# Where ScalarE takes the silu stage of the next sequence in a state-space mixer: chunk 5 or chunk 6

## The chip, the core and the metric

One core of one Trainium2 chip. The metric is the device time of one launch, in microseconds, as a median over runs; lower is better. The engines are called PE (TensorE), DVE (VectorE), ACT (ScalarE), POOL (GpSimd) and SP (SyncE) in the rows.

## The reference

Input x is (8, 1024, 128) in fp32: 8 sequences of 1024 tokens. Three layers run over it:

```
x = x + 0.5 * moe(layernorm(x))        # 8 experts, top 2 of them per token
x = x + mixer(layernorm(x))            # state-space layer
x = x + 0.5 * moe(layernorm(x))
```

Only the mixer is touched. It projects each token to z (256), xBC (512) and 4 raw time steps, and then:

```
xBC = silu(causal_conv4(xBC))          # xs (256), B (128), C (128)
dt  = softplus(dt_raw + bias); decay = exp(-exp(A_log) * dt)
h   = h * decay + (dt * xs) B^T        # per token, 4 heads of 64 x 128
y   = C h + D * xs
y   = rms(y * silu(z)) * norm_w
out = rms(y @ W_out) + x
```

## The kernel before, in words

The mixer works through 64 chunks of 128 tokens, t = 8b + c, with b the sequence (0 to 7) and c the chunk in it (0 to 7). Each engine has an order written out by hand, a loop over t, and semaphores join the orders.

For a chunk, TensorE's `front(t)` turns the tokens of xs and B into `b_tok` (L1191; with c = 0 two small products of `da` follow, L1195 and L1196), multiplies B and C (L1199) and sums the masked log decays (L1202). It waits for `s_si`, the silus of its sequence, ahead of L1191, and for `s_dm`, ScalarE's masks of this chunk, ahead of L1202. ScalarE's `front(t)` copies the tokens (L1356), with c = 0 takes the exponentials of the chunk decays (L1360), and then the decays (L1363). VectorE's `mix` makes the mixing matrices from these. `mid(t)` on TensorE makes y and the state update (L1221, L1225, L1227), VectorE's `after_mid(t)` reads them and writes y, TensorE's `turn_y` turns y (L1238), ScalarE's `y_copy` copies it (L1369) and squares y (L1374), TensorE's `project` multiplies by W_out (L1246), and ScalarE's `out_copy` copies the product and squares it (L1380, L1383). y copy and projection of chunk t - 1 are done in the loop step of t.

The next sequence is prepared beside this one. Convolutions (L1151, 12 products of 512 columns each) run on TensorE for sequences b + 1 and b + 2, in two alternating banks; `conv_copy` on ScalarE empties a bank (L1319) and the convolution two later waits for that. `zdt` and `z_copy` do the same for z and dt (L1162, L1324). In chunk 4 ScalarE takes `dt_exp`, VectorE ends dt in chunk 5. In chunk 5 also `turn(b + 2)`, `x_high`, `x_low` and an early convolution of sequence b + 2 run, the last at the very end of TensorE's step. In chunks 6 and 7 ScalarE brings the residual rows of b + 2 up to date (`norms.plus`, L227).

`silus(b + 1)` waits for the convolution copies, the z copies and the raw dt of sequence b + 1. It runs four silus of 128 x 1024 (L1331), then releases `s_si`, and one of 128 x 2048 for z (L1333), which releases `s_sz`, waited for by VectorE in `after_mid` of sequence b + 1. Silu and exp need different function tables, so a table load (ACT_TABLE_LOAD) stands ahead of the first silu and of the first exp behind it.

`mask(t + 2)` writes the masked log decays of the chunk after next (L1345, four products). In chunk 6 that is chunk 0 of the next sequence. The router work of the second mixture layer also rides in this loop, for TensorE and VectorE in chunks 3 to 7 (L566, L579, L634, L636); at L634 TensorE needs the bank that VectorE's `g_masked` (L1498) frees.

In the last sequences (b = 6 and 7) there is no sequence b + 2, so the early convolution, the convolution copies of chunks 6 and 7 and the residual rows are absent. From t = 54 on `mid(t)` stands ahead of `turn_y(t - 1)` in TensorE's step.

Of the kernel before, what the change touches and what calls it, by code (L numbers as in the profile page):

```python
# [101 lines left out]
def build(nc, io, out):  # L102
    ctx = ExitStack()
    with ctx:
# [880 lines left out]
        def mixer(tmp, r, s_w2, setup, first_rows, kept, stored, gates1):  # L985
# [91 lines left out]
            def turned_y(t):  # L1077
                return b_up[:, INNER:] if t < FREE else b_acc[t % 2][:, 0:INNER]

            def since(t, b, stage):  # L1080
                return t - (CT * (b + 1) + stage)
# [10 lines left out]
            with nc.Block(no_gpsimd_drain=True) as block:  # L1092
# [213 lines left out]
                def _(act):  # L1306
                    def x_high(b):
                        for h in range(2):
                            act.wait_ge(s_z, CT * b)
                            act.wait_ge(s_cv, 8 * b)  # L1310
                            turned.high(act, b, h, b_acc[h][:])

                    def conv_copy(b, g):
                        n = 8 * b + g
                        k, h = groups[g]
                        act.wait_ge(s_cv, n + 1)
                        if b >= 2:
                            act.wait_ge(s_mid, CT * (b - 2) + 4 * h + 4)
                        nc.scalar.activation(cT[b % 2][k][:, 512 * h:512 * (h + 1)], b_acc[n % 2][:], ACT.Identity,  # L1319
                                             bias=conv_b[:, k:k + 1]).then_inc(s_ce, 1)  # L1320

                    def z_copy(b, c):
                        act.wait_ge(s_z, CT * b + c + 1)
                        nc.scalar.activation(zr[b % 2][:, c, :], b_z[:, 0:ZW], ACT.Copy).then_inc(s_zc, 1)  # L1324

                    def silus(b):
                        act.wait_ge(s_ce, 8 * b + 8)
                        act.wait_ge(s_zc, CT * b + CT)
                        act.wait_ge(s_d0, b + 1)
                        for k in (2, 3, 0, 1):  # L1330
                            last = nc.scalar.activation(cT[b % 2][k][:], cT[b % 2][k][:], ACT.Silu)  # L1331
                        last.then_inc(s_si, 1)
                        nc.scalar.activation(zr[b % 2][:, :, 0:INNER], zr[b % 2][:, :, 0:INNER], ACT.Silu).then_inc(s_sz, 1)  # L1333

                    def dt_exp(b):
                        act.wait_ge(s_d0, b + 1)
                        nc.scalar.activation(e2[:], e1[:], ACT.Exp, scale=-1.0).then_inc(s_d1, 1)

                    def mask(t):
                        b, c = divmod(t, CT)  # L1340
                        act.wait_ge(s_da, b + 1)
                        if t >= 2:
                            act.wait_ge(s_sg, t - 1)
                        for h in range(HEADS):
                            last = nc.scalar.activation(dam[t % 2][:, h, :], upto[:], ACT.Copy, scale=da[b % 2][:, c, h:h + 1])  # L1345
                        last.then_inc(s_dm, 1)

                    def front(t):
                        i = t % 2
                        b, c = divmod(t, CT)  # L1350
                        act.wait_ge(s_tk, t + 1)
                        if t >= 2:
                            act.wait_ge(s_mid, t - 1)
                            act.wait_ge(s_xd, t - 1)
                        n = INNER + STATE
                        nc.scalar.activation(tok[i][:, 0:n], b_tok[:, 0:n], ACT.Copy).then_inc(s_tc, 1)  # L1356
                        if c == 0:
                            if b >= 2:
                                act.wait_ge(s_y, CT * (b - 1))
                            nc.scalar.activation(exs[b % 2][:].rearrange("p k c h -> p (k c h)"),  # L1360
                                                 b_tok[:, n:n + 2 * CT * HEADS], ACT.Exp)
                        act.wait_ge(s_sg, t + 1)
                        nc.scalar.activation(seg[i][:].rearrange("p h i -> p (h i)"), b_seg[:], ACT.Exp).then_inc(s_eg, 1)  # L1363

                    def y_copy(t):
                        act.wait_ge(s_yt, t + 1)
                        if t >= 1:
                            act.wait_ge(s_o, t)
                        nc.scalar.activation(yT[:], turned_y(t), ACT.Copy).then_inc(s_yc, 1)  # L1369
                        if t % CT == 0 and t >= 2 * CT:  # L1370
                            act.wait_ge(s_x2, t // CT - 1)
                        if t >= 1:
                            act.wait_ge(s_q1, t)
                        nc.scalar.activation(junk[:], y[t % 2][:].rearrange("p h d -> p (h d)"), ACT.Square,  # L1374
                                             accum_out=ssq[t // CT % 2][:, t % CT:t % CT + 1]).then_inc(s_q1, 1)

                    def out_copy(t):
                        b, c = divmod(t, CT)
                        act.wait_ge(s_o, t + 1)
                        nc.scalar.activation(ob[b % 2][:, c, :], b_z[:, 0:D], ACT.Copy)  # L1380
                        if t >= 1:
                            act.wait_ge(s_q2, t)
                        nc.scalar.activation(junk2[:], b_z[:, 0:D], ACT.Square,  # L1383
                                             accum_out=ssq2[b % 2][:, c:c + 1]).then_inc(s_q2, 1)
# [21 lines left out]
                    for t in range(TILES):  # L1406
                        b, c = divmod(t, CT)
                        more = b + 1 < B
                        if t + 1 < TILES:
                            front(t + 1)  # L1410
                        if c == 5:
                            y_copy(t - 1)
                            if b + 2 < B:
                                x_high(b + 2)
                        if t + 2 < TILES:
                            mask(t + 2)
                        if t >= 1 and c != 5:
                            y_copy(t - 1)
                        if more and c < ZSTEPS:
                            z_copy(b + 1, 2 * c)  # L1420
                        for ahead, g in CONVS[c]:
                            if b + ahead < B:
                                conv_copy(b + ahead, g)
                        if more and c == 5:
                            silus(b + 1)
                        if t >= 1:
                            out_copy(t - 1)
                        if more and c < ZSTEPS:
                            z_copy(b + 1, 2 * c + 1)
                        for q in range(ROUTED):  # L1430
                            h = since(t, q, TURN)
                            if h in (0, 1):
                                act.wait_ge(r.s_tr, KS * q + 2 * h + 2)
                                for n in range(2):
                                    r.xT_copy(act, KS * q + 2 * h + n, b_g[:, n * 2 * P:(n + 1) * 2 * P])
                            half = since(t, q, NORM)
                            if half in (0, 1):
                                act.wait_ge(s_fac, q + 3)
                                for n in (2 * half, 2 * half + 1):
                                    r.normed(act, KS * q + n, CT * q, rstd3[:, 2 * CT:], shift2[:, CT:])  # L1440
                        if more and c == 4:
                            dt_exp(b + 1)
                        if b + 2 < B and c in (3, 4):
                            act.wait_ge(s_fac, b + 1)
                            norms.act(act, b + 2, c - 3, rstd3[:, CT:2 * CT], shift2[:, 0:CT])
                        if b + 2 < B and c in (6, 7):
                            norms.plus(act, b + 2, c - 6, rstd_one[:], shift2[:, 0:CT])
# [668 lines left out]
```

## Time and profile before

| | |
|---|---|
| median of 3 runs | 1161.41 us (1161.07 to 1163.27) |
| the profiled execution: its own time | 1160.49 us |
| its span, first to last instruction | 1158.7 us |
| mean granted TensorE clock | 0.963 |
| busy: PE, PEld, DVE, ACT, POOL | 88%, 74%, 69%, 60%, 50% |
| token copy of chunk 0 to the last y copy of the mixer | about 340 to 866 us |

The rows further down come from this one execution. Times in a row of the timeline are the start in us from the span's start and the duration; a bracket is the idle time of that engine just ahead of the instruction and what ended it. Instructions of one engine can overlap by some 0.1 us in the rows, so start to start is the better measure of what one takes. "xN" merges N equal instructions.

### The profile page before, as it was taken

To read this page: it belongs to the slowest core of one execution; us is meant where nothing else is said; L and a number is where in the kernel's file an instruction comes from. 1 tells how busy PE (TensorE), PEld (TensorE's weight loads), DVE (VectorE), ACT (ScalarE), POOL (GpSimd) and SP (SyncE) were. 2 spreads that over 40 slices of the span, in tenths; PEclk is the share of its full clock that TensorE was granted. 3 is DMA by queue.
4 is the path that set the end of the run, shared out by engine and by line. 5 is a ranking of instruction groups with operands and counts; after the bars stand their busy time and mean duration, and the time that the engine had idled before them with its cause. 6 is when DMAs were issued, how large, how long until landed. Compare 5 with 4: busy or idle time off the path is not lost. (4 is left out here: it accounts for less than half of the span.)

```text
span 1158.7 us, 22989 instructions
## 1 busy us (share of the span) xinstructions
PE 1020.9 (88%) x6280; PEld 863.0 (74%) x6280; DVE 801.7 (69%) x2481; ACT 698.7 (60%) x1804; POOL 580.3 (50%) x885
## 2 busy tenths in 40 slices
PE   2899999999989899999999989997678999999940
PEld 1778988888868687777878767786457888888840
DVE  5883757677447679687868888677977664767652
ACT  3646444445487868678697877968555554444420
POOL 1777677462233233322323236561470667777775
PEclk9999999999999999899999999999998999999975
DMA  9845575553300000000000001010332344555542
GB/s 287 271 134 170 184 221 159 159 154 105 114 24 19 15 19 15 19 15 15 19 15 19 14 16 37 30 37 4 132 137 60 122 128 136 146 160 156 155 116 71
DMA packets 132263, 110.31 MB, mean 95 GB/s; under 512 B 15664, under 2 KB 116784, under 8 KB 132016
## 3 DMA queue, kind: packets, MB, share of 16 engines
q1 hardware_dynamic: 112288, 66.35, 19.1%
q0 software_dynamic: 16384, 33.59, 9.9%
q10 hardware_dynamic: 3472, 8.93, 2.1%
q8 instruction: 58, 0.95, 0.4%
q14 instruction: 61, 0.50, 0.1%
HBM read 51.40 MB, written 57.41 MB: 94 GB/s over the span
## 5 line engine op out<-in xcount | busy, mean ns | idle before, releaser
L724 POOL DMA_INDIRECT x_dispatched<-xn_sb,row x256 | 251.7, 983 | 147.6 <-DVE row L671 61.5
L450 POOL DMA_INDIRECT f_y_in<-y_dispatched,row x160 | 151.5, 947 | 78.3 <-POOL cleared L421 42.4
L1099 POOL TENSOR_TENSOR x_skip<-tok,d_skip 128x256 f32<-128x256 f32 x64 | 43.9, 686 | 279.6 <-DVE y L1537 160.5
L450 POOL DMA_INDIRECT y_in<-y_dispatched,row x96 | 97.5, 1015 | 67.0 <-ACT shared L1319 40.3
L1151 PE MATMUL bank<-xT_high,wc_high 128*128 128x512 f32 x256 | 123.7, 483 | 5.7 <-DVE xT_low L261 3.0
L864 ACT ACTIVATE e_sg<-banks 128x512 f32<-128x512 f32 x80 | 47.0, 588 | 113.9 <-PE banks L836 113.9
L864 ACT ACTIVATE f_sg<-banks 128x512 f32<-128x512 f32 x80 | 46.9, 586 | 109.4 <-PE banks L836 107.0
L884 DVE TENSOR_TENSOR f_hf<-f_sg,banks 128x512 f32<-128x512 f32 x80 | 53.9, 674 | 77.1 <-ACT f_sg L864 70.7
L1151 PE MATMUL bank<-xT_low,wc_high 128*128 128x512 f32 x256 | 102.2, 399 | 0.0
L1151 PE MATMUL bank<-xT_high,wc_low 128*128 128x512 f32 x256 | 101.5, 396 | 0.0
L884 DVE TENSOR_TENSOR e_hf<-e_sg,banks 128x512 f32<-128x512 f32 x80 | 54.0, 674 | 67.3 <-ACT e_sg L864 66.4
L856 PE MATMUL bank<-shared,f_hT 128*128 x624 | 82.9, 276 | 0.0
L856 PE MATMUL bank<-shared,e_hT 128*128 x624 | 82.8, 276 | 0.0
L1345 ACT ACTIVATE da_masked<-upto,da 128x128 f32<-128x128 f32 x256 | 81.1, 393 | 0.0
L856 PEld LDWEIGHTS bank<-shared,f_hT 128*128 128x128 f32 x624 | 75.9, 192 | 0.5 <-issue 0.5
L856 PEld LDWEIGHTS bank<-shared,e_hT 128*128 128x128 f32 x624 | 75.9, 192 | 0.1
L1225 PEld LDWEIGHTS bank<-x_dt,mix 128*128 128x128 f32 x512 | 70.5, 201 | 5.2 <-DVE y L1532 1.6
L1246 PE MATMUL banks<-w_out,yT 128*128 128x128 f32 x256 | 44.3, 298 | 30.4 <-ACT yT L1369 30.2
L834 PE MATMUL banks<-shared,f_xh 128*128 x156 | 69.2, 443 | 1.3 <-issue 1.3
L1246 PEld LDWEIGHTS banks<-w_out,yT 128*128 128x128 f32 x256 | 37.3, 198 | 43.9 <-ACT yT L1369 39.1
L1202 PE MATMUL banks<-da_masked,after 128*128 128x512 f32 x128 | 68.2, 615 | 1.7 <-ACT da_masked L1345 1.7
L834 PE MATMUL banks<-shared,e_xh 128*128 x156 | 69.2, 444 | 0.2 <-issue 0.2
(288 smaller groups left out, 2890.4 us busy)
## 6 DMA issues: line engine op xcount, KB each, us to landing
f_xr<-x_dispatched SPq DMA_DIRECT2D x76, 128.0 KB
y_dispatched<-f_yr SPq DMA_DIRECT2D x76, 128.0 KB
kept_xr<-x_dispatched SPq DMA_DIRECT2D x76, 128.0 KB, 2.2
y_dispatched<-e_yr SPq DMA_DIRECT2D x76, 128.0 KB, 1.9
w_split<-shared ACTq DMA_DIRECT2D x8, 640.0 KB
shared<-w_split SPq DMA_DIRECT2D x8, 640.0 KB, 5.5
x_sb<-in_x_dram SPq DMA_DIRECT2D x8, 512.0 KB, 8.7
x_dispatched<-xn_sb,row POOLq DMA_INDIRECT x256, 2.4
```

What stands on the lines that cost most here:

```text
L450: nc.gpsimd.indirect_dma_start(out=self.y_in[n % 4][k][:], out_offset=None, in_=self.rows[t], in_offset=bass.IndirectOffsetOnAxis(ap=row[k ...
L724: nc.gpsimd.indirect_dma_start(out=xd_dram[g.x_home], in_=xn_sb[:, t, :], in_offset=None, out_offset=bass.IndirectOffsetOnAxis(ap=row[k][: ...
L834: pe.matmul(to, high, w[:, 0:2 * H], start=True, stop=False)
L856: last = pe.matmul(to, self.hT[i % 2][:, 2 * u + c, :], w[:, at:at + D].bitcast(fp32), start=(c == 0), stop=(c == 1))
L864: nc.scalar.activation(self.sg[i % 2][:, 0:n, :], b_gu[i % 2][:].rearrange("p (u f) -> p u f", u=2)[:, 0:n, 0:H], ACT.Silu).then_inc(self. ...
L884: nc.vector.tensor_tensor(self.hf[i % 2][:, 0:n, :], self.sg[i % 2][:, 0:n, :], b_gu[i % 2][:].rearrange("p (u f) -> p u f", u=2)[:, 0:n, ...
L1099: nc.gpsimd.tensor_tensor(xsd[t % 2][:], tok[t % 2][:, 0:INNER].rearrange("p (h d) -> p h d", d=HD), bc(d_skip[:].unsqueeze(2), [P, HEADS, ...
L1151: last = pe.matmul(acc[:], wc[w][:, tap, k * P:(k + 1) * P], xTb[x][:, at:at + 512], start=(tap == 0 and i == 0), stop=(tap == CONV_K - 1 ...
L1202: pe.matmul(b_seg[:], after[:], dam[t % 2][:].rearrange("p h i -> p (h i)"), start=True, stop=True).then_inc(s_sg, 1)
L1225: pe.matmul(b_y[:, h * HD:(h + 1) * HD], mm[i][:, h, :], xdt[i][:, h, :], start=True, stop=True)
L1246: last = pe.matmul(b_z[:, 0:D], yT[:, k * P:(k + 1) * P], w_out[:, k, :], start=(k == 0), stop=(k == 1))
L1345: last = nc.scalar.activation(dam[t % 2][:, h, :], upto[:], ACT.Copy, scale=da[b % 2][:, c, h:h + 1])
```

## The change

In chunk 6 of a sequence that has a next one, ScalarE takes the copy of the turned y right behind its `front(t + 1)`, then the silu stage of the next sequence, then the mask of chunk t + 2. In chunk 5 the silu stage is gone. The last seven of the eight silu stages (sequences 1 to 7) move so; that of sequence 0 is taken ahead of the loop and stays.

```diff
--- before.py
+++ after.py
@@ -1412,17 +1412,18 @@
                             y_copy(t - 1)
                             if b + 2 < B:
                                 x_high(b + 2)
+                        if more and c == 6:
+                            y_copy(t - 1)
+                            silus(b + 1)
                         if t + 2 < TILES:
                             mask(t + 2)
-                        if t >= 1 and c != 5:
+                        if t >= 1 and c != 5 and not (more and c == 6):
                             y_copy(t - 1)
                         if more and c < ZSTEPS:
                             z_copy(b + 1, 2 * c)
                         for ahead, g in CONVS[c]:
                             if b + ahead < B:
                                 conv_copy(b + ahead, g)
-                        if more and c == 5:
-                            silus(b + 1)
                         if t >= 1:
                             out_copy(t - 1)
```

## Rows read from the trace of the kernel before

**Rows 1.** The page, busy time of each engine.

```profile
PE 1020.9 (88%) x6280; PEld 863.0 (74%) x6280; DVE 801.7 (69%) x2481; ACT 698.7 (60%) x1804; POOL 580.3 (50%) x885
```

**Rows 2.** Waits of PE, 380 to 810 us: total us, times, longest.

```profile
PE banks L1246 <- ACT yT L1369: 25.4, 18, 4.5
```

**Rows 3.** Timeline of PE, sequence 4: projection in chunk 6, front of chunk 7.

```profile
670.10 0.71 PE L1246 MATMUL banks<-w_out,yT 128*128 128x128 f32 x4 [2.19 <-ACT yT L1369]
...
672.41 0.49 PE L1191 MATMUL banks<-ident,shared 128*128 128x128 f32 x3
```

**Rows 4.** Timeline of ACT, sequence 2: chunks 5, 6 and the start of 7.

```profile
523.82 1.27 ACT L1345 ACTIVATE da_masked<-upto,da 128x128 f32<-128x128 f32 x4
525.11 1.28 ACT L1331 ACT_TABLE_LOAD   x1
526.40 3.90 ACT L1331 ACTIVATE shared<-shared 128x1024 f32<-128x1024 f32 x4
...
532.01 0.26 ACT L1380 ACTIVATE out_rows<-banks 128x128 f32<-128x128 f32 x1
...
532.42 0.48 ACT L1356 ACTIVATE tok<-banks 128x384 f32<-128x384 f32 x1
532.92 1.28 ACT L1363 ACT_TABLE_LOAD   x1
534.22 0.60 ACT L1363 ACTIVATE decay<-banks 128x512 f32<-128x512 f32 x1
...
535.88 0.37 ACT L1369 ACTIVATE yT<-bank 128x256 f32<-128x256 f32 x1
...
536.54 1.25 ACT L1319 ACTIVATE shared<-bank,conv_b 128x512 f32<-128x512 f32 x2
...
538.09 1.65 ACT L227 ACTIVATE x_sb<-x_sb,factor_shift,factor_rstd_and_one 128x128 f32<-128x128 f32 x4
...
541.53 0.22 ACT L1360 ACTIVATE chunk_decay<-banks 128x64 f32<-128x64 f32 x1
```

**Rows 5.** Timeline of PE, sequence 2 in chunk 6, and sequence 6.

```profile
529.51 0.49 PE L1191 MATMUL banks<-ident,shared 128*128 128x128 f32 x3
...
532.33 0.38 PE L1238 MATMUL bank<-ident,y 128*128 128x128 f32 x2
...
536.30 1.10 PE L1246 MATMUL banks<-w_out,yT 128*128 128x128 f32 x4 [2.19 <-ACT yT L1369]
...
800.95 0.38 PE L1238 MATMUL bank<-ident,y 128*128 128x128 f32 x2
```

**Rows 6.** Windows F:G: length, busy PE, PEld, DVE, ACT, POOL, clock, DMA share, GB/s.

```profile
392.30:410.43 18.13, 15.05 (x63) 12.03 (x62) 10.61 (x35) 14.13 (x35) 5.64 (x6) 0.81 0.04 11
458.09:477.37 19.28, 16.20 (x63) 12.60 (x62) 11.47 (x39) 14.23 (x35) 5.47 (x6) 0.73 0.06 15
529.51:545.12 15.61, 13.42 (x64) 10.68 (x63) 8.65 (x31) 13.24 (x34) 4.79 (x6) 0.89 0.04 11
598.75:611.20 12.45, 11.78 (x63) 9.16 (x62) 7.36 (x24) 11.60 (x33) 4.76 (x6) 1.00 0.05 12
663.31:677.31 14.00, 11.81 (x63) 9.16 (x62) 10.75 (x35) 13.13 (x34) 4.83 (x6) 1.00 0.05 11
734.34:749.98 15.64, 13.43 (x64) 10.67 (x62) 7.85 (x26) 13.24 (x34) 6.72 (x8) 0.89 0.05 17
797.11:815.29 18.18, 10.85 (x69) 8.23 (x68) 14.81 (x52) 12.34 (x29) 1.46 (x2) 0.91 0.01 1
```

**Rows 7.** Timeline of PE, sequence 4, chunk 7.

```profile
680.28 0.26 PE L634 MATMUL banks<-r_selb,before_bf 128*128 128x192 bf16 x1 [2.36 <-DVE g_masked L1498]
```

**Rows 8.** Windows after two idle spells, and ahead of F in sequence 3.

```profile
536.40:539.90 3.50, 3.50 (x15) 3.32 (x16) 0.00 (x0) 3.34 (x11) 0.00 (x0) 0.51 0.09 23
670.10:673.50 3.40, 3.40 (x26) 3.25 (x27) 2.87 (x9) 3.40 (x12) 0.07 (x1) 1.00 0.11 24
...
594.50:597.90 3.40, 3.40 (x9) 2.66 (x10) 3.02 (x13) 3.40 (x4) 0.00 (x0) 0.50 0.00 0
```

## The prediction, made before the changed kernel was run

> **What bounds the kernel now.** I read the page's busy shares first, then the waits of TensorE in the mixer, then the sequence 2 hand-over instruction by instruction, and last a table of the same stretch in all seven hand-overs. TensorE is busy for 88% of the span [rows 1], so a microsecond that it stands still is a microsecond of the total unless something else would have stopped it. Between 380 and 810 us the one large reason it stands still is L1246, the output projection, waiting for ScalarE's copy of the turned y: 25.4 us in 18 places, the longest 4.5 [rows 2]. Typical is the row at 670.10: 2.19 us idle ahead of the projection in chunk 6 of sequence 4 [rows 3]. ScalarE makes it wait: in chunk 5 the silu stage stands ahead of the next chunk's token copy and decays, and these stand ahead of the y copy [rows 4].
>
> I call F the start of TensorE's `front(8b+7)`, its first work of chunk 6 (L1191 at 529.51 for b = 2 [rows 5]), and G the start of the projection in chunk 7 (545.12 for b = 2). The table of rows 6 runs from F to G for b = 0 to 6. Everything that the change touches lies in it, as the y copies and silus of before and after all release work ahead of G.
>
> **The change part by part.** No instruction is added or dropped, and the moved step issues no DMA, so SP and POOL are passed by nothing. The table loads stay too: silu's load ahead of the stage, exp's load at the first exponential after it, which is the chunk decays of chunk 7 (L1360) instead of the decays of chunk 6 (L1363). What moves is when ScalarE's 6.90 us (load 525.11 to the out copy at 532.01 [rows 4]) stands in the way.
>
> *Part 1, what leaves chunk 5.* After the mask ScalarE would go on at 525.1 with the out copy (0.41, by 532.01 to 532.42 [rows 4]) and then want the tokens of chunk 7, which TensorE turns only from F = 529.51 [rows 5]. TensorE is at work on an early convolution until then, so F doesn't move. ScalarE therefore idles about 4 us where it now works: this is the price of the change, and nothing hides it if ScalarE's list is what sets G.
>
> *Part 2, chunk 6, from F.* Tokens and decays follow TensorE, and the turned y(8b+5) is there 0.38 after L1238 at 532.33 [rows 5]: the y copy starts at F + 3.25, so the projection starts by F + 4.6, after a convolution and with no wait. From then on ScalarE is the chain, with start-to-start times of rows 4: y copy and squares 0.66 (535.88 to 536.54), the silu stage 6.90, the mask 1.27, two convolution copies and the out copy 1.55 (536.54 to 538.09), the residual rows 1.55 (1.65 less some 0.1 overlap), the token copy 0.50 (532.42 to 532.92), exp's table load 1.30, chunk decays about 0.12 more (0.22 less the overlap), decays and mask 1.66 (534.22 to 535.88), then 0.42 from the y copy to the projection (535.88 to 536.30 [rows 4, 5]). Sum: 3.25 + 0.66 + 6.90 + 1.27 + 1.55 + 1.55 + 0.50 + 1.30 + 0.12 + 1.66 + 0.42 = 19.2 us from F to G.
>
> *Part 3, what TensorE does inside these 19.2 us.* Projection and the middle products take 2.3 (670.10 to 672.41 [rows 3]), so it reaches `front(8b+8)` at F + 7 and waits for the four silus (load 1.29 + 3.90 after F + 3.91, so F + 9.1): 2 us idle. It then turns the tokens and waits for the mask of 8b+8, which is behind the z silu, until F + 12.1: 2 us more. Behind these in its queue are a convolution (which also needs the bank that the first convolution copy frees, at F + 12.7), the turn of y and the projection. The convolution ends by F + 16, and it waits again till 19.2. VectorE gets decays and products of chunk 6 sooner than now and is not the bound, except below.
>
> *Part 4, against the time it takes now.* The intervals F to G of before are 18.13, 19.28, 15.61, 12.45, 14.00, 15.64, 18.18 [rows 6]. For b = 0 to 3 and 5 the loss is 19.2 less these: +1.1, -0.1, +3.6, +6.7, +3.6. For b = 4 it is 5.2, but today TensorE waits 2.36 for VectorE right after G, at 680.28 [rows 7], and that wait will be over: +2.8. Sequence 6 has no convolutions and no residual rows in these chunks. TensorE turns y there at 800.95 [rows 5], behind the middle products; the copy begins at 801.4, and 0.66 + 6.90 + 1.27 + 0.41 + 0.50 + 1.30 + 0.12 + 1.66 + 0.42 = 13.2 puts G at 814.6 against 815.29: -0.7. The sum is **+17.0 us**. After G the order is as before and TensorE sets the pace, so nothing gives this back. The 6.7 of b = 3 is the least sure: its F is late because TensorE ran at the lower clock just before (594.50 to 597.90 at 0.50 [rows 8]); with a full-clock F it would be about 1.7 less.
>
> *Part 5, the clock, a cost that the trace bounds from both sides.* After idle time of 2.19 us the granted clock was 0.51 for 3.50 us in one hand-over (1.2 GHz of 2.4) and 1.00 in another [rows 8]; at worst, in sequence 1, it was 0.73 on the mean of 19.28 us [rows 6], 5.2 us lost. So the price of one idle spell is 0, 1.7 or up to 5.2 us. Some of it already stands in the intervals of before. With the change TensorE has three idle spells in 12 us, and a slow stretch after the first two is covered (convolution at half pace still ends near F + 18.9). One that begins at the third falls on the projection and the middle products and is on the path. I take 1.7 in half of seven places, **+6**, because the two rows nearest to such an idle are one of each kind; the ends are 0 and +36 (5.2 in each).
>
> A rule here speaks against the change more strongly: by the Trainium skill, TensorE: Matmul & The Clock Gate, What's actually happening, the throttled state is the default and activity releases it. Taken strictly, each third spell would bring the slow stretch and the clock term would be +12 instead of +6. The row at 670.10 with 1.00 behind it [rows 8] is why I stay with half.
>
> Another page would change Part 2: the Trainium skill, ScalarE: Activation LUTs, What ACT_TABLE_LOAD costs, puts a switch at 1.28 plus a drain of 1.38, which would make F to G about 22.0 and the sum 19 larger. In rows 4 the loads take 1.28 and the next instruction starts 0.01 to 0.02 later, so the trace does not agree and the sum leaves the drain out.
>
> **Sum.** 17 + 6 = 23 over the profiled execution's own 1160.5 is 1183.5; its median of three runs is 0.9 higher, so **1184 us**.
>
> **The rivals.**
> - *Faster: the y copy comes first and nothing takes its place.* The wait at L1246 is real and the y copy does move ahead of the silu stage. If the tail of chunk 6 (mask, convolution copies, tokens) found cover, the whole 25.4 us would be the bound of the gain [rows 2]: 1136 at best. It decides at F to G: there is a gain where that interval is now over 19.2, and the rows say so in one case of seven, by 0.1, and by -0.7 in sequence 6. For it to win, ScalarE would need TensorE's `front` some 3 us sooner.
> - *No change.* The silu stage is only passed from one wait to another: that would need F to come about 2.4 us sooner (17 / 7) than 529.51. Against it: TensorE is solid with matmuls before F. About 1161.
> - *Milder.* The clock costs nothing and b = 3 and 5 lose less, since slow stretches in before (0.89 and 0.73 in rows 6) don't return: +3 to +9, 1164 to 1170.
> - *The clock takes more.* Each hand-over gets a slow stretch on the path, and two get a long one: 17 + 7 x 1.7 + 2 x 3.5 = +36, so 1197 to 1198. For it: the first two sequences, with means of 0.81 and 0.73 [rows 6], show that long ones occur. With 5.2 in each it would be +53, 1214.
> - *The change doesn't do what it says.* It can't be dropped: ScalarE runs in program order, and rows 4 show its instructions in just that order.
>
> **How the numbers follow.** Forecast 0.66; more clock 0.19; milder 0.06; no change 0.04; faster 0.05. A measurement of this kernel tells about 0.2% (2.3 us) from no change, so slower is 0.66 + 0.19 + 0.06 = 0.91, same 0.04, faster 0.05. The range: low end 17 with b = 3 less 1.7, no clock term, and 0.8 less in each of the other six, for a sum of eleven start-to-start times that is a little long: +10.5, with the median 0.9 above the profiled execution, so 1171 to 1172; I take 1171. High end: the rival with more clock, 1198.
>
> **What would show it.** Right: L1331's table load comes right behind the squares of chunk 6 (4 us later in the chain), ScalarE idle for about 4 us ahead of the token copy L1356 of chunk 7 with PE L1191 as releaser; no wait at L1246 in chunk 6; instead TensorE waits for silu L1331 at L1191, for L1345 at L1202 and, in chunk 7, at L1246; seven intervals F to G near 19 to 21, and exp's table load at L1360 in place of L1363. Wrong: if F moves, if G stays within 16 us of F, if those waits are short, or if the granted clock dips are no more than in before.

## The result and the profile after

The changed kernel takes 1181.89 us (median of 10 runs, 1179.43 to 1184.33); the kernel before took 1164.26 us in the runs beside it (median of 10, 1159.04 to 1169.46). The ratio is 1.0155, 95% interval 1.0132 to 1.0178: slower by 15 to 21 us. The profiled execution of the changed kernel took 1182.57 us with a span of 1180.9, 22.1 more than the span of before. The medians differ by 17.6 us; the two executions differ by more, as that of before was among its faster ones.

The page's busy line, to be held against [rows 1], has the same number of instructions on every engine. TensorE is busy for 10.5 us more, at a mean clock of 0.951 where it was 0.963.

```profile
PE 1031.4 (87%) x6280; PEld 866.3 (73%) x6280; DVE 804.1 (68%) x2481; ACT 699.1 (59%) x1804; POOL 580.9 (49%) x885
```

Windows over the mixer show where the time went. The first of each pair begins with TensorE's `front(0)`. The second begins 12.24 us behind the last `front`, which is 866.00 in the trace of before and 886.84 in that of after. Columns: stretch, length, busy us (and instructions) of PE, PEld, DVE, ACT and POOL, granted clock, DMA share, GB/s. First before, then after.

```profile
339.59:866.00 526.41, 474.25 (x2662) 380.76 (x2662) 404.86 (x1277) 398.55 (x1130) 203.83 (x221) 0.97 0.10 31
866.00:1158.70 292.70, 241.35 (x1638) 213.29 (x1638) 178.76 (x494) 121.86 (x274) 187.48 (x326) 0.91 0.44 124
```

```profile
340.90:886.84 545.94, 483.28 (x2667) 382.75 (x2665) 407.20 (x1277) 398.12 (x1131) 205.46 (x222) 0.95 0.10 30
886.84:1180.86 294.02, 242.31 (x1636) 213.88 (x1635) 178.61 (x494) 121.42 (x271) 186.56 (x325) 0.91 0.44 124
```

The mixer is 19.5 us longer. The 1.3 us ahead of it and the 1.3 us behind it are in stages that the change doesn't touch.

The waits of TensorE, 380 to 840 us (total, times, longest), answer to [rows 2]:

```profile
PE banks L1191 <- ACT shared L1331: 19.7, 7, 4.9
PE banks L1246 <- ACT yT L1369: 13.5, 18, 1.4
PE banks L1202 <- ACT da_masked L1345: 9.0, 7, 1.8
```

The wait at the projection falls to 13.5 us (before, it is 25.4 up to 810 us and 25.9 up to the end of the last hand-over), but two new ones appear, each seven times: on the silus and on the mask. Those of ScalarE in the same stretch show the price itself, idle time ahead of the token copy, which was 12.4 us in all before:

```profile
ACT tok L1356 <- PE banks L1191: 29.2, 8, 4.5
```

ScalarE's timeline in the hand-over of sequence 2, to be held against [rows 4]:

```profile
526.62 0.22 ACT L1383 ACTIVATION_READ_ACCUMULATOR squares<-banks 128x1 f32 x1
531.35 0.49 ACT L1356 ACTIVATE tok<-banks 128x384 f32<-128x384 f32 x1 [4.51 <-PE banks L1191]
532.43 0.60 ACT L1363 ACTIVATE decay<-banks 128x512 f32<-128x512 f32 x1 [0.59 <-PE banks L1202]
534.06 0.38 ACT L1369 ACTIVATE yT<-bank 128x256 f32<-128x256 f32 x1 [1.03 <-PE bank L1238]
...
534.86 1.28 ACT L1331 ACT_TABLE_LOAD   x1
536.15 3.90 ACT L1331 ACTIVATE shared<-shared 128x1024 f32<-128x1024 f32 x4
539.95 1.90 ACT L1333 ACTIVATE shared<-shared 128x2048 f32<-128x2048 f32 x1
541.75 1.26 ACT L1345 ACTIVATE da_masked<-upto,da 128x128 f32<-128x128 f32 x4
542.92 1.24 ACT L1319 ACTIVATE shared<-bank,conv_b 128x512 f32<-128x512 f32 x2
...
544.47 1.65 ACT L227 ACTIVATE x_sb<-x_sb,factor_shift,factor_rstd_and_one 128x128 f32<-128x128 f32 x4
546.00 0.48 ACT L1356 ACTIVATE tok<-banks 128x384 f32<-128x384 f32 x1
546.50 1.28 ACT L1360 ACT_TABLE_LOAD   x1
...
549.56 0.37 ACT L1369 ACTIVATE yT<-bank 128x256 f32<-128x256 f32 x1
```

ScalarE has nothing to do from 526.8 to 531.35, where it used to run silus. From the y copy of chunk 6 at 534.06 on it never stops until that of chunk 7 at 549.56, 15.50 us later. TensorE in the same stretch, to be held against [rows 5]:

```profile
530.82 0.49 PE L1191 MATMUL banks<-ident,shared 128*128 128x128 f32 x3
...
535.26 0.60 PE L1246 MATMUL banks<-w_out,yT 128*128 128x128 f32 x4
...
540.10 0.55 PE L1191 MATMUL banks<-ident,shared 128*128 128x128 f32 x3 [2.48 <-ACT shared L1331]
...
543.07 2.08 PE L1202 MATMUL banks<-da_masked,after 128*128 128x512 f32 x2 [1.75 <-ACT da_masked L1345]
...
549.99 0.71 PE L1246 MATMUL banks<-w_out,yT 128*128 128x128 f32 x4 [1.43 <-ACT yT L1369]
```

The first projection (535.26) has no bracket: it does go at once, 4.4 us behind F = 530.82. The stops are those at 540.10, 543.07 and 549.99 = G. Sequences 0 to 5 all have the first two; the third is between 0.54 and 1.43 us in five of them and absent in sequence 1, where TensorE gets there just as the y copy ends. The windows from F to G for all seven hand-overs, in the place of [rows 6]:

```profile
392.46:411.63 19.17, 14.61 (x63) 10.46 (x61) 10.85 (x35) 16.96 (x34) 5.52 (x6) 0.82 0.04 11
459.42:478.58 19.16, 14.93 (x63) 10.80 (x61) 11.71 (x39) 16.96 (x34) 5.52 (x6) 0.82 0.04 12
530.82:549.99 19.17, 13.51 (x64) 9.73 (x62) 10.36 (x34) 16.96 (x34) 5.52 (x6) 0.91 0.04 12
602.21:621.37 19.16, 14.61 (x63) 10.67 (x62) 10.29 (x34) 16.96 (x34) 5.75 (x6) 0.82 0.04 11
673.59:692.76 19.17, 14.75 (x63) 10.82 (x61) 14.87 (x47) 16.96 (x34) 5.52 (x6) 0.82 0.05 12
747.32:766.48 19.16, 14.54 (x63) 10.42 (x61) 8.35 (x26) 16.96 (x34) 7.50 (x8) 0.82 0.05 17
813.71:834.77 21.06, 14.08 (x69) 10.49 (x68) 14.89 (x53) 14.38 (x28) 1.46 (x2) 0.68 0.00 1
```

Six of the seven are 19.16 or 19.17 us, with ScalarE busy for the same 16.96 each time and the clock anywhere from 0.82 to 0.91. An interval that repeats to 0.01 us while TensorE's clock varies isn't TensorE's: it is ScalarE's list. From one y copy to the next that list takes 15.50 or 15.51 us in all six, with no idle time in it. Before, the same six ranged from 12.45 to 19.28 [rows 6].

### The profile page after: what moved, and what is told of

Read it like the earlier page. It is cut to its first block and busy times, and to the rows that moved or that the text cites. A ratio compares the mean times of both kernels' runs of the same rounds, so it can differ in the third digit from the quotient of the medians.

```text
span 1180.9 us, 22989 instructions
## 1 busy us (share of the span) xinstructions
PE 1031.4 (87%) x6280; PEld 866.3 (73%) x6280; DVE 804.1 (68%) x2481; ACT 699.1 (59%) x1804; POOL 580.9 (49%) x885
## 5 line engine op out<-in xcount | busy, mean ns | idle before, releaser
L1151 PE MATMUL bank<-xT_high,wc_high 128*128 128x512 f32 x256 | 128.1, 500 | 5.7 <-DVE xT_low L261 3.0
L1202 PE MATMUL banks<-da_masked,after 128*128 128x512 f32 x128 | 73.4, 658 | 9.6 <-ACT da_masked L1345 9.6
L1151 PEld LDWEIGHTS bank<-xT_high,wc_high 128*128 128x128 f32 x256 | 50.7, 198 | 27.6 <-issue 16.5
L1225 PE MATMUL bank<-x_dt,mix 128*128 128x64 f32 x512 | 66.1, 273 | 0.8 <-DVE y L1533 0.8
```

The costliest lines, as they stand in the source:

```text
L1151: last = pe.matmul(acc[:], wc[w][:, tap, k * P:(k + 1) * P], xTb[x][:, at:at + 512], start=(tap == 0 and i == 0), stop=(tap == CONV_K - 1 ...
L1202: pe.matmul(b_seg[:], after[:], dam[t % 2][:].rearrange("p h i -> p (h i)"), start=True, stop=True).then_inc(s_sg, 1)
L1225: pe.matmul(b_y[:, h * HD:(h + 1) * HD], mm[i][:, h, :], xdt[i][:, h, :], start=True, stop=True)
```

## The experiments

Each ran beside the kernel before, on the same chip; medians and ratios are against that. All diffs are in ScalarE's loop unless another engine is named. Where the silus are said to be in chunk 5, they stand as in the kernel before.

**1. The silu stage one chunk later, but ahead of the front.** It tells apart "a chunk later" and "behind the front".

```diff
+                        if more and c == 6:
+                            silus(b + 1)
                         if t + 1 < TILES:
                             front(t + 1)
...
-                        if more and c == 5:
-                            silus(b + 1)
```

> The silu stage is in chunk 6, one chunk later in the list, but ahead of that chunk's front instead of behind its decays and y copy; only the out copy of chunk 5 (0.4 us) changes sides. Theory: ScalarE has no idle time ahead of the stage, so the time is that of the kernel before, ratio 0.997 to 1.003. Rival (being a chunk later costs, since the silus are released later): near the changed kernel, 1.01 and more.

1160.83 us against 1161.39, ratio 0.9993 (0.9966 to 1.0019): no change. The stage starts at 525.76 in sequence 2, right behind the squares of the out copy. So neither the chunk in which it stands nor the later release of the silus costs anything; its place behind the front does, since the front waits for TensorE.

**2. The front sooner.** The changed kernel, with TensorE's early convolution taken out of the end of chunk 5 and done in chunk 6, which brings F forward.

```diff
-            EARLY = (2, 0)
+            EARLY = None
...
-                        if c == 5 and b + 2 < B:
-                            conv(b + 2, EARLY[1])
```

> The changed kernel, and TensorE's early convolution (2.9 us) leaves the end of chunk 5 for chunk 6, so that F comes 2.9 us sooner in six sequences. Theory: G stays 19.2 us behind F and most of 6 x 2.9 = 17 us comes back, so about the kernel before: ratio 0.998 to 1.006 against it, the wait for the token copy in ScalarE 1.5 us instead of 4.5. Rival (the chain hangs on TensorE's own amount of work between F and G): G - F grows to 22 and the ratio stays at 1.013 to 1.02.

1177.16 us against 1161.39, ratio 1.0144 (1.0091 to 1.0197). Against the theory's 1.006 this is a miss. The windows F to G of the first four sequences say why:

```profile
389.40:409.11 19.71, 16.43 (x76) 12.09 (x74) 14.20 (x44) 17.50 (x38) 5.56 (x7) 0.91 0.05 14
453.19:472.92 19.73, 16.49 (x76) 12.37 (x74) 15.10 (x48) 17.51 (x38) 5.58 (x7) 0.91 0.06 15
522.27:544.79 22.52, 18.18 (x76) 13.38 (x75) 12.64 (x43) 16.97 (x34) 5.58 (x6) 0.85 0.04 10
594.12:616.67 22.55, 18.23 (x77) 13.24 (x76) 12.63 (x43) 16.97 (x34) 5.59 (x6) 0.85 0.04 9
```

In sequences 0 and 1 the interval is nearly what it was although 2.8 us of convolution moved into it, and from one `front(8b + 1)` to the next these sequences take 63.2 and 63.8 us instead of 66.5 and 67.0: 3 us each come back, as the theory has it. From sequence 2 on, router work (L579) stood between the products of chunk 5 and the convolution. With the convolution gone, TensorE stops right behind F for VectorE's router logits, and its clock is low afterwards (0.85 over the interval). Its stop, and ScalarE's two y copies of sequence 3 (L1367 in this kernel):

```profile
596.10 0.49 PE L1199 MATMUL banks<-shared 128*128 128x128 f32 x2 [1.46 <-DVE r_logit L587]
...
600.73 0.38 ACT L1367 ACTIVATE yT<-bank 128x256 f32<-128x256 f32 x1 [1.85 <-PE bank L1238]
...
616.25 0.37 ACT L1367 ACTIVATE yT<-bank 128x256 f32<-128x256 f32 x1
```

In sequence 5 the interval is 19.84 again. So in sequences 2 to 4 the gain was used up by a new stop on VectorE and by half-speed products ahead of the y copy: it starts at F + 6.6 where it started at F + 3.2. From there to the y copy of chunk 7 it is 15.52 us, without idle time, as in the changed kernel. The rival's numbers came out in these three sequences (F to G of 22.5, ratio 1.014), but not its mechanism: the list behind the y copy has its length whatever TensorE has to do meanwhile. What the theory had wrong is that the list would begin 3.24 us behind any F.

**3. The order inside the chain.** The changed kernel with mask and convolution copies ahead of the silu stage.

```diff
                         if more and c == 6:
                             y_copy(t - 1)
-                            silus(b + 1)
...
                                 conv_copy(b + ahead, g)
+                        if more and c == 6:
+                            silus(b + 1)
```

> The changed kernel with mask and convolution copies ahead of the silu stage in chunk 6 instead of behind it. Theory (G is F plus the sum of ScalarE's list, whatever its order): F to G stays 19.1 to 19.4 us and the ratio to the kernel before stays at 1.013 to 1.018; the stop at L1191 grows by 2.4 us and the one at L1202 vanishes. Rival (the second stop, on the mask at L1202, costs by itself): F to G shrinks by 1.5 us or more, ratio 1.005 or less.

1182.83 us against 1160.76, ratio 1.0191 (1.0156 to 1.0225). The stops of TensorE on silus and mask are now one:

```profile
PE banks L1191 <- ACT shared L1331: 36.0, 7, 6.1
```

The intervals F to G are 19.78, 19.77, 19.18, 19.26, 19.38, 19.17 and 19.45 us. The two waits of the changed kernel, 19.7 and 9.0, had no price of their own: melted into one of 36.0, they leave the interval where it was or up to 0.6 longer. In sequences 0 and 1 the 0.6 comes from the mask, which now stands so early that it waits 0.50 us for VectorE's `da` (L1491) and makes the list 16.12 us long. In sequences 2 to 5 the list is 15.51 us again; in 3 and 4 TensorE, held back longer at its front, gets to the projection 0.1 and 0.2 us behind the y copy. In sequence 6 the interval is 1.6 shorter, for a reason of its own (see below). The sum of the list counts, and its order only where an entry then has to wait. The ratio is a little above the 1.018 that was expected.

**4. Without the table loads.** The changed kernel; the silu stages of sequences 1 to 7 use a plain copy, so silu is left out there and no table is loaded in the loop.

```diff
-                            last = nc.scalar.activation(cT[b % 2][k][:], cT[b % 2][k][:], ACT.Silu)
+                            last = nc.scalar.activation(cT[b % 2][k][:], cT[b % 2][k][:], ACT.Silu if b == 0 else ACT.Copy)
```

> The changed kernel, and the silu stages of sequences 1 to 7 use a plain copy in place of the silu function: same sizes, but no silu there, so that neither the silu table nor the exp table is loaded in the mixer's loop (it leaves out the silus of these sequences). Theory: F to G falls from 19.2 by both loads, 2.6 us, to 16.6, and the time by 15 to 20 us to about that of the kernel before, ratio 0.998 to 1.003. Rival (a load overlaps other work, so that only part of it is on the path): less than 1.5 us each, ratio 1.007 and more.

1165.46 us against 1160.76, ratio 1.0043 (1.0018 to 1.0068), a little outside the expected 0.998 to 1.003. By the two ratios it is some 13 us below the changed kernel, where 15 to 20 were expected. F to G in sequences 2, 3 and 4, and the two y copies of sequence 2 (L1370 in this kernel):

```profile
526.37:542.72 16.35, 13.55 (x64) 10.20 (x62) 10.48 (x34) 14.20 (x32) 4.43 (x5) 0.90 0.04 10
594.89:611.26 16.37, 13.57 (x63) 10.12 (x62) 10.44 (x34) 14.23 (x32) 4.69 (x5) 0.90 0.04 9
665.00:682.44 17.44, 14.64 (x64) 10.86 (x63) 13.74 (x40) 14.55 (x33) 5.20 (x6) 0.80 0.04 12
...
529.61 0.38 ACT L1370 ACTIVATE yT<-bank 128x256 f32<-128x256 f32 x1 [1.03 <-PE bank L1238]
...
542.25 0.39 ACT L1370 ACTIVATE yT<-bank 128x256 f32<-128x256 f32 x1
```

From y copy to y copy ScalarE now takes 12.64 us instead of 15.50. These 2.8 us are both loads of 1.28 and 0.1 for each overlap that they prevent. Where the clock was 0.90, F to G fell by all of it. Where it was 0.80, as in sequence 4, TensorE gets to the projection 1 us behind the y copy and sets G itself, at F + 17.44; so do sequences 0, 1 and 5 (17.3 to 17.5), which is why less came back than expected. Both loads are on the path of the changed kernel. By the Trainium skill, ScalarE: Activation LUTs, What ACT_TABLE_LOAD costs, two switches with their drains would be 5.3 us; 2.8 us were removed here, so the trace does not agree.

**5. Only the first two hand-overs changed.**

```diff
-                        if more and c == 6:
+                        if b < 2 and c == 6:
                             y_copy(t - 1)
                             silus(b + 1)
...
+                        if more and b >= 2 and c == 5:
+                            silus(b + 1)
```

> The change for the hand-overs of sequences 0 and 1 alone; in 2 to 6 the silu stage stays in chunk 5. Theory (each hand-over costs 19.2 us less what F to G took before, and in these two that was 18.1 and 19.3): +1 us, ratio 0.998 to 1.003. Rival (a price that is the same in each, 3 us): +6, ratio 1.005.

In the trace the intervals are 19.18 and 19.17 us in the two changed ones, then 15.64, 12.43, 13.97, 15.61 and 18.17, each within 0.04 of [rows 6]. The time from `front(1)` to `front(17)` is 133.3 us, 1.1 longer than before. But the measured ratio is 1.0039 (1.0016 to 1.0062), 1165.52 us against 1160.76, which is nearer to the rival's +6 than to +1: by the time, the expectation missed. The profiled execution shows such an excess, and shows it elsewhere. Its span is 4.8 us longer than that of before; 1.1 of them lie in the two changed loops, 2.1 ahead of `front(0)` and 1.5 between `front(0)` and `front(1)`, which no edit touches. In the twelve traces of this case `front(0)` starts anywhere from 339.0 to 342.4 us, and `front(1)` follows 6.5, 7.7 or 9.2 us behind it. Whether the other nine runs are longer for the same reason isn't shown.

**6. All but sequence 6 changed.** As the last, with `b < 6` in the place of `b < 2`, and the silus of b = 6 in chunk 5.

> The change for sequences 0 to 5; sequence 6, which has no convolutions to cover a wait, keeps its silu stage in chunk 5. Theory: its F to G falls from 21.1 back to about 18.2 us, and the time by 3 us against the changed kernel, ratio to the kernel before 1.011 to 1.014. Rival (the step of sequence 6 only looks long, since the slow clock comes there anyway): F to G stays at 20 and more, ratio 1.015 and more.

F to G of sequence 6 is 18.18 us, as before the change, and its loop from `front(49)` to `front(57)` takes 63.7 us instead of 66.5. The time, 1181.28 us with a ratio of 1.014 (1.0102 to 1.0177), doesn't resolve 3 us. By the trace the 2.9 us of sequence 6 go with the move; how much of them comes every time is taken up below.

**7. The y copy sooner and the silu stage left in chunk 5.** Three places for the copy in chunk 6: ahead of the mask, ahead of the whole front, and between the token copy and exp's table load.

```diff
                         if t + 1 < TILES:
                             front(t + 1)
...
+                        if more and c == 6:
+                            y_copy(t - 1)
                         if t + 2 < TILES:
                             mask(t + 2)
-                        if t >= 1 and c != 5:
+                        if t >= 1 and c != 5 and not (more and c == 6):
                             y_copy(t - 1)
```

> The silu stage stays in chunk 5; in chunk 6 alone the copy of the turned y goes ahead of the mask (1.27 us). Theory (ScalarE's list ahead of the projection sets the path, and the price of the change is only the idle time that it opens ahead of the token copy): the wait at the projection in chunk 6 shortens by 1.2 us in each of seven sequences, so 8 to 14 us less than the kernel before, ratio 0.988 to 0.993. Rival (the early copy itself does harm, since the mask behind it stops TensorE at L1202): same time or slower, with a wait of 1 us and more on L1345.

> The kernel with the y copy ahead of the mask and the silu stage in chunk 5, once more with more rounds. Theory: the gain of the first time holds, ratio 0.985 to 0.990, level with the y copy behind the token copy. Rival (the first measurement was a lucky one of four): 0.990 to 0.995.

> The silu stage stays in chunk 5; in chunk 6 the copy of the turned y goes ahead of the whole front (token copy, exp's table load, decays, mask). Theory: the copy comes 0.3 us behind the silu stage, the projection of chunk 6 no longer waits, and G comes 2.4 us and more sooner: 17 to 28 us less than the kernel before, ratio 0.976 to 0.986. Rival (the copy's place doesn't matter since the mask and tokens behind it take its role): 0.99 to 1.00.

> The silu stage in chunk 5, and in chunk 6 the copy of the turned y between the token copy and exp's table load. Theory (what counts is that the projection isn't kept waiting and that neither tokens nor mask come much later): at least as good as the y copy ahead of the mask alone, 0.982 to 0.990. Rival (the decays, 0.7 us later here, are the next thing to be late): 0.99 and more.

| y copy of chunk 6 | median us | before us | ratio (95%) |
|---|---|---|---|
| ahead of the mask | 1148.01 | 1161.39 | 0.9873 (0.9824 to 0.9921) |
| the same, again | 1151.53 | 1163.06 | 0.9878 (0.9840 to 0.9915) |
| ahead of the front | 1151.63 | 1161.39 | 0.9904 (0.9875 to 0.9934) |
| behind the token copy | 1149.66 | 1160.76 | 0.9901 (0.9876 to 0.9926) |

All three are faster than the kernel before by about 1%, and their intervals overlap, so none is shown to be the best. The first was expected at 8 to 14 us and gave 13.4, and held in the second measurement (expected 0.985 to 0.990). The copy behind the token copy, expected at 0.982 to 0.990, lies on the border to its rival (0.99 and more). F to G in the first trace of the first one, sequences 0, 2 and 6:

```profile
393.96:407.64 13.68, 11.79 (x64) 9.08 (x63) 9.90 (x34) 13.65 (x35) 4.90 (x5) 1.00 0.04 10
521.16:533.97 12.81, 11.79 (x63) 9.07 (x62) 8.64 (x32) 12.78 (x33) 4.67 (x5) 1.00 0.05 13
782.70:801.53 18.83, 14.07 (x70) 10.17 (x69) 15.36 (x54) 12.24 (x29) 1.46 (x2) 0.66 0.00 1
```

Putting 1.27 us of mask behind the copy took 4.4 us out of the first interval and 2.8 out of the third: the projection's wait fell from 3.08 to 1.89 us in the one and from 2.19 to 1.02 in the other, and the clock stayed at 1.00 in both. Sequences 4 and 6 lost by it: from `front(8b + 1)` to `front(8b + 9)` they take 1.2 us more than before, and TensorE waits 3.14 us for VectorE at L634 in sequence 4, where it waited 2.36. In the second trace of the same kernel the first two intervals were 17.0 and 15.3 us with the clock at 0.80 and 0.89: the clock part of the gain comes and goes. The copy ahead of the front was forecast at 17 to 28 us and gave 10. In its trace the loops of sequences 4 and 6 take 2.6 and 2.7 us more than before, with a wait of 2.19 us for VectorE's y at L1238 in the one and of 2.54 at L1221 in the other. That fits VectorE being late with tokens and decays that come later, but it was not tried apart.

## Why the prediction was right, and where two of its terms were not

- **What bounds the kernel, and Part 1.** Right. F stays where TensorE's convolution puts it, and ScalarE idles 4.51 us ahead of the token copy (forecast about 4). Experiment 1 shows that this idle time is the price: without it the later place costs nothing.
- **Part 2, 19.2 us from F to G.** Right to 0.04 us in six of seven: y copy at F + 3.24, then silus, mask, copies, residual rows, tokens and exp's table at L1360, as listed. Two small misses nearly cancel: the mask takes 1.17 us start to start (535.88 less 534.71 in [rows 4]), not 1.27, and from the y copy to silu's table load it is 0.80, not 0.66.
- **Part 3.** Right in kind: three stops, but for sequence 1, which has two. In size they were 2.5, 1.8 and 1.4 us in sequence 2, where 2, 2 and 3 were expected. The third was shorter because the mask and convolution products before it ran in part at half speed (L1202 at 543.07 takes 2.08 us, against 1.02 at 531.37).
- **Part 4, the losses by sequence.** The intervals F to G grew by 1.0, -0.1, 3.6, 6.7, 5.2 and 3.5 us in sequences 0 to 5, as worked out (for b = 4 the wait for VectorE at L634 went, so its loop grew by 2.7). For b = 3 F also came 1.5 us earlier in its loop than before, with its slow stretch gone, so its loop grew by 5.3: the doubt voiced there, put at 1.7 us, was in place.
- **Sequence 6 failed, -0.7 forecast and +2.9 measured.** The working took all its products at full clock, and so took G to be the end of ScalarE's list. In the trace two low stretches lie in the path, and the list has to wait for TensorE's turn of y:

```profile
815.50:819.00 3.50, 3.50 (x14) 2.79 (x13) 3.06 (x16) 0.60 (x1) 0.00 (x0) 0.51 0.00 0
822.40:832.70 10.30, 6.26 (x21) 4.75 (x21) 6.45 (x21) 10.11 (x20) 0.85 (x1) 0.50 0.00 1
...
825.66 0.90 PE L1191 MATMUL banks<-ident,shared 128*128 128x128 f32 x3 [4.89 <-ACT shared L1331]
...
834.34 0.38 ACT L1369 ACTIVATE yT<-bank 128x256 f32<-128x256 f32 x1 [1.80 <-PE bank L1238]
```

  The first, after a stop of 0.36 us, halves the middle products that sequence 6 has ahead of the turn of y, so the y copy comes at F + 5.9 instead of F + 4.3. The second, after TensorE had stood for 4.89 us, halves the products between the mask and the turn of y; here no ScalarE work is left to cover that, and the y copy waits 1.80 us. Experiment 6 takes the 2.9 us away. The first stretch doesn't come every time. From F to the first projection of sequence 6 the granted clock was 0.73 in the trace of experiment 2, but 1.00 in those of experiments 3 and 4, with the same order of work and the same stop of 0.36 us. There the y copy came at F + 4.25, near the forecast F + 4.3, and G at F + 19.45 and F + 18.35. So some 1.6 us of the miss come in some executions only; the rest is the wait of 1.80 us.
- **Part 5, the clock term, failed in size: +6 taken, about 0 behind G in sequences 0 to 5.** Slow stretches came in each hand-over, but inside F to G, where ScalarE's list covered them. Behind G the products ran at full clock, as the window from G to the next front says:

```profile
549.99:552.30 2.31, 2.31 (x17) 2.16 (x18) 0.00 (x0) 2.31 (x9) 0.07 (x1) 1.00 0.11 28
```

  The next front is 2.31 us behind G in sequences 0 to 3 and 5, against 2.20 before. The third stop was 1.4 us at most, and no fall followed G in any of the six. The forecast weighed the rows after two stops of 2.19 us as one of each kind. In [rows 6] four of the five sequences among 0 to 5 with a stop of 2.19 to 3.08 us ahead of the projection have a clock of 0.73 to 0.89, so half was low for stops of that size; the stop at G was not of that size. By the Trainium skill, TensorE: Matmul & The Clock Gate, What's actually happening, activity is what releases the throttle; read strictly, as in the prediction, that made a fall behind every third stop and +12, and the trace doesn't agree with that reading.
- **The sum.** 17.0 from the intervals and 6 from the clock were forecast; the mixer grew by 19.5 in the profile. The +3.6 of sequence 6 and the -6 of the clock partly cancel, and b = 3 takes another 1.4 off. The total of 1184 against 1181.89 is closer than its terms deserve, and another piece of luck is in it. The forecast starts from a median of 1161.4 for the kernel before, whose median over ten runs is 1164.26. The rise was forecast at 22.6 us and measured at 17.6 (15 to 21) between the medians. The trace has 22.1, of which 2.6 lie outside the mixer.

The rivals: the faster one fell with the row at 535.26, since the wait it counted on did vanish and the tail found no cover, as its own condition said. The one with more clock fell with the windows F to G and with the clock of 1.00 behind G. No change is excluded by the interval of the ratio. The milder one (+3 to +9) fell by its size, though it had two points right: the clock cost nothing in sequences 0 to 5, and b = 3 lost less than 6.7.

## What to carry to other kernels

An in-order engine's long stage is cheapest where that engine would otherwise wait for another. Look for the idle gap first, and don't put the stage behind a wait that ends the gap. When a chain is one engine's list, the sum of the list from its last outside release sets the time, and reordering inside it moves the waits from one reader to another, at no price as long as no entry then has to wait itself. Here the short copy that another engine waits for was the thing to move, not the long stage that delayed it: 1.3 us of mask put behind it gave 1.2%.

## What was not expected of the hardware

The changed kernel is steadier than the kernel before: 1179.43 to 1184.33 in ten runs against 1159.04 to 1169.46. Traces show one reason. With the order of before, the same interval varies with the clock; in the trace of experiment 1, whose chain is that of before, it was, for sequences 0 to 3:

```profile
395.32:413.44 18.12, 15.05 (x64) 11.53 (x62) 10.68 (x35) 14.22 (x33) 5.91 (x6) 0.81 0.06 15
461.10:477.62 16.52, 13.44 (x64) 10.60 (x62) 9.90 (x36) 14.13 (x33) 4.82 (x6) 0.90 0.04 10
531.27:543.70 12.43, 11.78 (x64) 9.16 (x63) 7.33 (x24) 11.59 (x30) 4.80 (x6) 1.00 0.05 13
595.80:614.54 18.74, 16.54 (x63) 12.84 (x62) 10.24 (x34) 13.36 (x32) 5.48 (x6) 0.73 0.06 15
```

Against [rows 6], sequence 1 lost 2.8 us less and sequence 3 took 6.3 us more, with no change in the work. So the order of before, with its stops of 2 to 3 us ahead of the projection, carries such a spread, and a single profiled execution of it is uncertain by that much. It isn't what made the profiled execution of experiment 5 longer, whose intervals agree with [rows 6] to 0.04 us.
